# Second attention: the causal mask added by VectorE in PSUM in place of TensorE matmuls

## The edit

The four mask matmuls of a head are dropped. VectorE adds `mask_b` to the diagonal 128 x 128 of each block in PSUM, in place, ahead of the maximum of that block. The add of the next block is issued before the maximum of the present one.

```diff
+    hidden = s("later_keys_hidden")
...
                     for e, (a, x) in enumerate(((0, 0), (0, 1), (1, 0))):
                         last = pe.matmul(here, qT[par][:, a, i * P:(i + 1) * P], kTh[par][:, x, 0:cols],
                                          start=e == 0, stop=e == 2)
-                        if e == 0:
-                            pe.matmul(s_ps[:, Q_AT[i] + i * P:Q_AT[i] + cols], G["ident_b"][:, :], G["mask_b"][:, :],
-                                      start=False, stop=False)
                     last.then_inc(s_mm, 1)
...
+            def hide_later_keys(n, i):
+
+                dve.wait_ge(s_mm, n * PIECES + upto[i])
+                here = s_ps[:, Q_AT[i] + i * P:Q_AT[i] + (i + 1) * P]
+                dve.tensor_tensor(here, here, G["mask_b"][:, :], ALU.add).then_inc(hidden, 1)
+
             def maxima(n):
                 par = n % 2
-                for i in order:
-                    dve.wait_ge(s_mm, n * PIECES + upto[i])
+                hide_later_keys(n, order[0])
+                for k, i in enumerate(order):
+                    if k + 1 < PIECES:
+                        hide_later_keys(n, order[k + 1])
+                    dve.wait_ge(hidden, n * PIECES + k + 1)
                     dve.tensor_reduce(nmax[par][:, i:i + 1], s_ps[:, Q_AT[i]:Q_AT[i] + (i + 1) * P], X, ALU.max,
                                       negate=True).then_inc(max_ready, 1)
```

## The program it belongs to

```python
def _L1_attn_ref(x, W_K, W_Q, W_V, W_O):
    k = jnp.einsum('ihd,bpd->biph', W_K, x)
    q = jnp.einsum('ihd,bpd->biph', W_Q, x)
    v = jnp.einsum('ihd,bpd->biph', W_V, x)
    scores = jnp.einsum('biph,biqh->biqp', k, q)
    mask = jnp.tril(jnp.ones((pos, pos), dtype=x.dtype))
    masked = scores * mask - jnp.float32(10000000000.0) * (1.0 - mask)
    attn = jax.nn.softmax(masked / jnp.sqrt(jnp.float32(d_head)), axis=-1)
    z = jnp.einsum('biqp,biph->biqh', attn, v)
    z_flat = jnp.transpose(z, (0, 2, 1, 3)).reshape(b, pos, -1)
    return jnp.einsum('df,bqf->bqd', W_O, z_flat)
```

## The kernel as it stood

| | |
|---|---|
| time, median of 3 | 1514.41 us (1514.13 to 1515.84) |
| the profiled execution | 1514.23 us, its span 1512.5 us |
| TensorE matmul busy | 1130.2 us (75%) |
| VectorE busy | 1100.9 us (73%) |
| ScalarE busy | 684.2 us (45%) |
| GpSimd busy | 664.8 us (44%) |
| scores of the second attention (first and last start) | 707.8 to 1292.5 us |

### One profiled run, no edit

The page is one execution under the profiler, slowest core; times in us unless marked ns, Lnnn a source line. Parts: engine busy times, 40 slices in busy tenths (PEclk is TensorE's granted clock), DMA queues, the critical chain, the costliest instruction groups (busy, mean ns, idle before and its releaser), DMA issues. The chain is left out here.

```text
span 1512.5 us, 28040 instructions
## 1 busy us (share of the span) xinstructions
PE 1130.2 (75%) x10132; PEld 789.4 (52%) x10132; DVE 1100.9 (73%) x2529; ACT 684.2 (45%) x1729; POOL 664.8 (44%) x899
## 2 busy tenths in 40 slices
PE   3898888888776426624898998999999999625640
PEld 2555555554443326522565665666666666525640
DVE  6598989998886546615898786878887778536625
ACT  2454555555443235513655544454555454225520
POOL 2254545546877107751433223345555432105770
PEclk8899999999997657866999999999999999958765
DMA  8198655765566079943775498667744434259958
GB/s 244 40 207 168 165 122 136 147 129 134 137 135 137 2 176 205 230 56 111 157 161 115 74 173 195 145 154 185 149 104 98 79 71 71 53 136 201 241 76 278
DMA packets 474030, 211.65 MB, mean 140 GB/s; under 512 B 352965, under 2 KB 471283, under 8 KB 473888
## 3 DMA queue, kind: packets, MB, share of 16 engines
q1 hardware_dynamic: 456848, 188.49, 56.9%
q0 software_dynamic: 14976, 20.81, 7.3%
q10 hardware_dynamic: 2064, 0.52, 0.2%
HBM read 74.04 MB, written 54.33 MB: 85 GB/s over the span
## 5 line engine op out<-in xcount | busy, mean ns | idle before, releaser
L915 ACT ACTIVATE p<-s_ps,nmax 128x512 f32<-128x512 f32 (+3 forms) x256 | 131.8, 526 | 171.8 <-DVE nmax L1072 171.8
L1842 ACT ACTIVATE p_<-s_ps_,nmax_ 128x512 f32<-128x512 f32 (+3 forms) x256 | 131.7, 526 | 117.3 <-DVE nmax_ L1927 115.8
L1392 POOL TENSOR_SCALAR p_hl<-p,rinv 128x512 f16<-128x512 f32 (+3 forms) x256 | 173.1, 676 | 22.1
L2124 POOL TENSOR_SCALAR p_hl_<-p_,rinv_ 128x512 f16<-128x512 f32 (+3 forms) x256 | 160.4, 626 | 22.1
L2122 POOL TENSOR_SCALAR rinv_s_<-rinv_ 128x4 f32<-128x4 f32 x64 | 14.9, 233 | 331.8 <-DVE rinv_ L1932 301.4
L1086 DVE SCALAR_TENSOR_TENSOR p_hl<-p,rinv_s,p_hl 128x512 f16<-128x512 f32 (+3 forms) x256 | 147.8, 627 | 17.1 <-POOL p_hl L1392 17.1
L811 PE MATMUL s_ps<-kT,qT 128*128 128x512 f16 (+3 forms) x768 | 141.0, 313 | 24.3 <-ACT p L915 22.6
L1941 DVE SCALAR_TENSOR_TENSOR p_hl_<-p_,rinv_s_,p_hl_ 128x512 f16<-128x512 f32 (+3 forms) x256 | 139.6, 567 | 7.0 <-POOL p_hl_ L2124 7.0
L1710 PE MATMUL s_ps_<-kTh,qT_ 128*128 128x512 f16 (+3 forms) x768 | 129.2, 299 | 7.0 <-DVE kTh L1921 7.0
L1724 PE MATMUL o_ps_<-pT,v 128*128 128x512 f16 (+3 forms) x768 | 116.3, 302 | 15.8 <-issue 11.1
L1072 DVE TENSOR_REDUCE nmax<-s_ps 128x1 f32<-128x512 f32 (+3 forms) x256 | 107.3, 477 | 8.1 <-PE s_ps L811 7.6
(11 more groups left out here) (277 smaller groups left out, 2532.1 us busy)
## 6 DMA issues: line engine op xcount, KB each, us to landing
sums<-blank_sums SPq DMA_DIRECT2D x32, 512.0 KB, 3.5
rows<-blank_rows SPq DMA_DIRECT2D x8, 1386.0 KB, 9.6
gu<-gupT SPq DMA_DIRECT2D x48, 192.0 KB
gu_<-gupT SPq DMA_DIRECT2D x48, 192.0 KB, 6.2
sums_sb<-sums SPq DMA_DIRECT2D x16, 512.0 KB, 5.9
y<-sums SPq DMA_DIRECT2D x16, 512.0 KB, 8.7
xs<-rows SPq DMA_DIRECT2D x12, 462.0 KB, 5.2
xs_<-rows SPq DMA_DIRECT2D x12, 462.0 KB, 5.3
```

Of the source, the lines that this page charges most:

```text
L915: act.activation(p_tile(n, i), s_ps[:, Q_AT[i]:Q_AT[i] + (i + 1) * P], ACT.Exp, bias=nmax[par][:, i:i + 1], accum_out=total[par][:, i:i + ...
L1392: pool.tensor_scalar(split_part(n, i, 0), p_tile(n, i), rinv[par][:, i:i + 1], P_SCALE, ALU.mult, ALU.mult).then_inc(hi_pool, 1)
L1842: act.activation(p[par][:, Q_AT[i]:Q_AT[i] + cols], s_ps[:, Q_AT[i]:Q_AT[i] + cols], ACT.Exp, bias=nmax[par][:, i:i + 1], accum_out=total[ ...
L2124: pool.tensor_scalar(split_part(n, i, 0), p[par][:, Q_AT[i]:Q_AT[i] + (i + 1) * P], rinv[par][:, i:i + 1], P_SCALE, ALU.mult, ALU.mult).th ...
```

## On the chip

Slower: a run takes 1.8% more time than it did.

The changed kernel takes 1539.8 us (median of 4, 1537.85 to 1546.29) against 1514.27 us: a ratio of 1.0175 with a 95% interval of 1.0144 to 1.0207, so it is slower by 22 to 31 us. The prediction had 1519 us, 1504 to 1531: the right side, a fifth of the size.

A forecast was written before the change was run, and what follows sets the result against it. The prediction took TensorE to bound plain turns of the second attention and VectorE to lack slack where weights are split. Plain turns -4 us, weight-splitting turns +7 and side-work turns +2 summed to +5 us: 1519 us, range 1504 to 1531.

The forecast's parts named there:

- An add costs VectorE 0.2 us after overlap, 0.8 us a head.: VectorE, second attention: four adds over 128x128 a head, estimated from a 281 ns maximum at 0.2 us each after overlap.
- All four adds lie ahead of the exponential of block 2, and K ends about 0.7 us later.: VectorE's chain to Q and K: the adds delay K about 0.7 us, against 0.9 us of slack before the scores.
- A plain turn, one without side work, stays with TensorE and keeps its 0.22 us.: Second attention: dropping four mask matmuls frees 0.22 us of an 8.72 us turn; about 20 such turns, -4 us.
- The 14 turns that split weights go to 9.2 us and lose 0.5 us each, 7 us in all.: Second attention: VectorE, at 8.48 us from V to V, would need 9.2 us against 8.72; +0.5 us each, +7 us.
- About 30 turns with layer norm, sums or routing lose 0.05 us each, 2 us in all, since the slack takes most of it in.: Turns with side work on VectorE: those over some 2 us hold TensorE up, others gain; +0.05 us each, +2 us.
- The other side, nearly all turns keep their 0.22 us, 1501 us.: Adds overlap to about 0.1 us each or loaded turns hide them: -13 us, 1501 us; faster by over 0.2% had chance 0.25.
- Adds of 0.3 us each would end at some 1530 us.: VectorE's adds in the second attention: at 0.3 us each even plain turns gain nothing, time some 1530 us.

## Looking back

### Why the prediction was wrong

The kernel became slower by 25.5 us where 5 were forecast. The main cause is that four adds take about 0.8 us of VectorE's time a head, ahead of the exponentials, while only 15 of the 63 intervals between heads had room for all of them. (An interval runs on VectorE from the reciprocal of one head's sums to that of the next; together they took 582.3 us before and 613.8 after.) With useless matmuls put into TensorE's long waits, so that its clock held there, the other 48 intervals still lost 26.1 us (7.6 in the 14 with splitting of weights, 2.5 in three that wait for transposes, 16.0 in the 31 with side work) and the 15 won 3.3. On top, TensorE's clock fell to 1.2 GHz behind the longer waits, about 9 us more. With the mask matmuls left in and the adds made as well the kernel took 24.5 us more than before (1536.6 against 1512.2 us). With the mask left out altogether it gained only 2 to 5 us (1510.1 against 1512.2 us, a ratio of 0.9966).

- *An add costs VectorE 0.2 us after overlap, 0.8 us a head.* Right. The trace has 288 ns for one, and in a turn without side work 2.99 us from V to the low parts of the probabilities (1027.93 to 1030.92) against 2.20 before (1007.43 to 1009.63): 0.79 us for four. The Trainium skill, "VectorE: DVE Perf Modes", section "The perf-mode tier table", lets an add of two tensors and a reduction over PSUM both run at the single rate only. The trace is in line with it, with 288 ns for the add and 277 ns for the maximum of the same size.
- *All four adds lie ahead of the exponential of block 2, and K ends about 0.7 us later.* The first half is misread: three lie ahead of the maximum of block 2 and the fourth behind it. The delay is right, since Q and K come behind the exponentials of all blocks: from the start of V's low part to the end of K's it was 6.80 us (1007.43 to 1014.23) and became 7.51 (1027.93 to 1035.44).
- *A plain turn, one without side work, stays with TensorE and keeps its 0.22 us.* Right: 8.72 us became 8.50, and 0.16 us was left of the 1.10 us by which K was ahead of the scores. There are 15 such turns and not 20, 2.9 us in place of 4.
- *The 14 turns that split weights go to 9.2 us and lose 0.5 us each, 7 us in all.* The sum is right, 7.4 us, and partly by luck. The six that took about as long as a plain turn went to 8.84 us, from 8.12 to 8.85, and lost 0.34 each on average; the other eight lost 0.67 each.
- *About 30 turns with layer norm, sums or routing lose 0.05 us each, 2 us in all, since the slack takes most of it in.* This is the step that failed. The 31 such intervals lost 24.8 us, 0.80 each; at full clock still 16.0 us, 0.52 each, and 20 of them lost between 0.6 and 0.8 us, nearly the whole of the adds. The slack was read off a plain turn and lent to turns that were never looked at. 27 of the 31 already took more than 8.9 us before the change. VectorE's own work filled some. In others a transpose or another item between the projections turned the order of the two PSUM banks, so that TensorE waited for K ahead of V (1.20 us before, 1.42 after), and the plain turn's slack did not exist. With four adds of the same size put on VectorE behind K, where the exponentials do not wait for them, the kernel still lost 20.6 us (1533.7 against 1513.1 us). There intervals of the first kind grew by 0.65 to 0.9 us, while five with such a wait, in which VectorE had been idle for 2.3 to 3.3 us, kept their time to 0.01 us; two with such a wait and 1.8 us of idle VectorE grew by 0.9 and 1.2 us. So the main part is VectorE's time wherever the adds stand, and in a few turns it is their place ahead of the exponentials.
- *The clock.* It was not in the sum at all. Between the first and the last head the changed kernel has 41.0 us at a granted clock of 0.50, in 11 stretches that came again in a second profile; the kernel before has 3.4 us. Eight of them stand behind a wait of TensorE for K of 1.42 to 1.86 us, three at waits of over 2 us. At the places where 1.42 and 1.86 us were waited the kernel before had waited 1.20 and 1.64 us, and its clock held. With 12 useless matmuls put into each of nine such waits 10.2 us at half rate were left, and the kernel took 1533.1 us in place of 1540.0. But the length of a wait does not decide alone: with the mask matmuls left in beside the adds, the same eight waits were as long and only three had half clock behind them. What else decides was not tested.
- *What the half clock costs.* 30.7 us less of it gave 9.1 us back: 1.5 us where TensorE was the limit behind the wait (an interval went from 11.69 to 10.19 us when its 3.4 us at half rate were gone), 0.5 to 0.9 us in four others, and nothing in one. The Trainium skill, "TensorE: Matmul & The Clock Gate", section "Terms", puts the penalty of a throttled time at that time multiplied by 1 less the clock's share; as an estimate by that rule 41.0 us would cost 20.5 us. The trace comes near it in the first sort of interval, with 1.5 us for an estimate of 1.7, and stays well below it in the others.
- *The other side, nearly all turns keep their 0.22 us, 1501 us.* Ruled out. With the mask matmuls gone and no adds at all the 63 intervals gave 3.7 us, 3.4 of them in the 15 plain ones: here removing work from TensorE paid almost only in the turns that end on TensorE.
- *Adds of 0.3 us each would end at some 1530 us.* The adds were as cheap as put, 0.2 us each, and the time was higher all the same.

What stays open besides: three intervals in the first half, the 22nd to the 24th, in which TensorE waits for transposed probabilities to land, took 34.4 us before and 36.6 to 38.2 us in most of the other kernels, with the mask left out too. They took 34.8 us with the adds behind K. Why they differ was not tested; it is 2 to 4 us of any single profile.

### What to carry to other kernels

Before moving work off an engine, cut the stage into its turns and ask for each which engine it ends on: here the turn of 8.72 us with TensorE busy throughout stood for 15 intervals of 63, and the slack of one sort of turn said nothing of the others. Move work only in the turns that have room: adds in the plain turns alone, with the mask matmuls kept in the others, gave a ratio of 0.9978, adds everywhere 1.0175. And look at the granted clock behind every wait of TensorE that a change makes longer: here three waits that grew from 1.2 to 1.4 us each brought another 1.5 us of half clock, though with the mask matmuls left in two of the three did not.

### What the runs showed of the hardware

- A wait of TensorE of 1.42 us between well filled stretches was followed by 3.4 us at a granted clock of 0.50, in two profiles at the same turn; a wait of 1.20 us at that turn of the kernel before was not. Twelve matmuls that nothing reads, put into the wait, kept the clock at 1.00: more work, less time.
- The same wait of 1.42 us at the same turn, with the four mask matmuls a head left in, was followed by matmuls at full clock, and in the changed kernel itself a wait of 1.85 us near the end was too. The kernel before waited 2.47 us early on, with its clock at 1.00. So the length of one wait does not tell what the clock will do.
- The half rate cost nothing where something else bounded the turn: one interval with splitting of weights, the 13th, took 11.92 us with a half-rate stretch in it and 11.93 without.
- Four adds over 128x128 in PSUM, in place, took 0.79 us of VectorE with maxima in between, and four in SBUF, one behind the other, 0.89 us.
